# Layer norm's 1/std also written to a PSUM bank, from which VectorE's product with the mean reads it

## The chip, the cores and the metric

The kernel runs on one core of one Trainium2 chip. The metric is the time of one execution on the device, in microseconds, as the median of several runs. The kernel before was run three times: 496.25, 497.08 and 499.43 us, so its median is 497.08 us.

## The reference

There are 3125 tokens of 256 values and 50000 edges, sorted by destination. The reference is a graph convolution with a residual, followed by a mixture of six experts with a residual:

```python
x = x + gnn(layernorm(x), edges, W, bias, gamma, beta)
x = x + ffn(layernorm(x), router weights, expert weights)
```

where, shortened,

```python
def _layernorm(x, axis=-1, eps=1e-05):
    m = jnp.mean(x, axis=axis, keepdims=True)
    v = jnp.var(x, axis=axis, keepdims=True)
    return (x - m) / jnp.sqrt(v + eps)
```

The graph part multiplies the normalised rows by W, sums them over the edges with degree scales, normalises each column over all tokens, applies relu and adds the input. In the expert part a router (256 to 128 to 6, with relu and softmax) picks two experts per token, and the two expert outputs (three layers of 256 by 256) are summed with the softmax of their two weights. The change touches the second layer norm, the one ahead of the router and the experts.

## The kernel before

The tokens lie in 25 tiles of 128 partitions (NT = 25). The program has two blocks. The first (up to L715) does the first layer norm and the sums over the edges, and takes about half of the time. The second (from L856) takes its result and has three stages.

The first stage of it is a ring over groups of four tiles: seven groups (GROUPS = 7, L807), six of four tiles and one of a single tile. For group g, TensorE transposes the columns of the graph part back to rows (L1341, banks 0 to 2). VectorE adds them to the residual `xx` (L1170), takes mean and variance of each row (L1173, L1175, L1177) into `mv2`. ScalarE takes the square root of variance plus epsilon into `rstd2` (L1017). VectorE, in its next turn, makes the reciprocal in place (L1162), and from it and the mean the shift `nm2` = -mean * 1/std (L1163). ScalarE then writes the normalised tile, x * rstd2 + nm2, to `ybuf` under the name `ftok` (L1000), from where SyncE stores it to `f_d` in HBM. TensorE transposes it (L1352, banks 3 and 4), ScalarE copies that to SBUF (L1006), TensorE multiplies with the router's first matrix (L1363, banks 5 and 6), ScalarE applies relu (L1013), TensorE multiplies with the second matrix (L1369). VectorE adds the router's bias to the logits (L1138) and finds the two largest (L1145, L1148, L1152, L1153). L1152 is a minimum of two tensors in SBUF.

The order of the work is written out by hand on every engine. ScalarE's loop (L987) does, in turn g, the columns' relu (L983, in the first turns), L1000 of group g-1, L1006 of group g-2, L1013 of group g-3 and L1017 of group g. VectorE's loop (L1155) does L1138 of group g-5, L1162 and L1163 of group g-1, L1170 to L1177 of group g, and L1145 to L1153 of group g-5. TensorE's loop (L1330) does L1341 of group g, L1352 of g-2, L1363 of g-3, L1369 of g-4. The engines meet by semaphores: `t_s2` says that the square root is ready, `t_v2` that `rstd2` and `nm2` are. The helper `link` (L1095) makes VectorE wait for the end of the instruction that it wraps.

Meanwhile GpSimd splits the expert weights, 18 matrices, each into a high part by a copy (L926) and a low part by a subtraction (L928), both from SBUF to SBUF with 512 elements per partition. SyncE loads the weights and stores `f_d` (L866 to L871).

The second stage makes the slot tables that sort tokens by expert (VectorE L1187 to L1240). The third stage is the loop over units of 384 tokens (GpSimd gathers at L941 and scatters at L950, TensorE's products at L190), and the final sums. Bank 7, which the change uses, is written by TensorE only from L1395 on, behind the slot tables, and by the expert products (L1432). No DMA and no queue of SyncE or GpSimd stands between the changed lines.

Of the kernel before, what the change touches and what calls it, by code (L numbers as in the profile page):

```python
# [23 lines left out]
ALU = mybir.AluOpType  # L24
# [55 lines left out]
def build(nc, x, src, dst, W, bias, gamma, beta, rw1, rb1, rw2, rb2, w1, b1, w2, b2, w3, b3, out):  # L80
    ctx, ctx1, ctx2 = ExitStack(), ExitStack(), ExitStack()
    with ctx:
        def sb(name, shape, dt, scope=ctx):
            return scope.enter_context(nc.sbuf_tensor(name, shape, dt))

        def ps(name, shape, scope=ctx, dt=fp32):
            return scope.enter_context(nc.psum_tensor(name, shape, dt))

        def sem(name):
            return ctx.enter_context(nc.semaphore(name))  # L90
# [510 lines left out]
        def _(pe):  # L601
# [91 lines left out]
            with pe.If(general > 0):  # L693
# [19 lines left out]
                with pe.Fori(0, NGX) as g:  # L713
# [12 lines left out]
        st6b, mv2, rstd2 = sb("st6b", [P, NT, 6], fp32, ctx2), sb("mv2", [P, NT, 2], fp32, ctx2), sb("rstd2", [P, NT], fp32, ctx2)  # L726
# [34 lines left out]
        nm2 = sb("nm2", [P, NT], fp32, ctx2)  # L761
        bank = [ps(f"bank{i}", [P, 512], ctx2) for i in range(8)]
# [22 lines left out]
        t_var2, t_v2, t_s2, t_f, t_ft, t_fh = (sem("ln_var_ready"), sem("ln_scale_ready"), sem("ln_std_ready"), sem("f_ready"), sem("f_transposed"),  # L785
                                             sem("f_columns_ready"))
# [24 lines left out]
        def tiles_of(g):  # L811
            return 4 if g < NG else 1
# [279 lines left out]
        def _(dve):  # L1092
            chain = [0]

            def link(ins):  # L1095
                chain[0] += 1
                ins.then_inc(t_dve, 1)
                dve.wait_ge(t_dve, chain[0])
# [34 lines left out]
            def shifted_logits(q):  # L1133
                ts = slice(4 * q, 4 * q + tiles_of(q))
                dve.wait_ge(t_lg, q + 1)
                if q == 0:
                    dve.wait_ge(t_w, 16 * 4)
                link(nc.vector.tensor_tensor(lg[:, ts, 0:NEXP], bank[5 + q % 2][:, 0:8 * tiles_of(q)].rearrange("p (t e) -> p t e", e=8)[:, :, 0:NEXP],  # L1138
                                             rb2b[:].unsqueeze(1).to_broadcast([P, tiles_of(q), NEXP]), ALU.add))
                dve.sem_inc(t_lgb, 1)  # L1140

            def largest(q):

                for t in range(4 * q, 4 * q + tiles_of(q)):
                    last = nc.vector.max(top[:, t, :], lg[:, t, :])  # L1145
                link(last)
                for t in range(4 * q, 4 * q + tiles_of(q)):
                    last = nc.vector.max_index(top_no[:, t, :], top[:, t, :], lg[:, t, :])  # L1148
                link(last)

                at = slice(4 * q, 4 * q + tiles_of(q))
                nc.vector.tensor_tensor(both[:, 0, at], top_no[:, at, 0], top_no[:, at, 1], ALU.min)  # L1152
                link(nc.vector.tensor_tensor(both[:, 1, at], top_no[:, at, 0], top_no[:, at, 1], ALU.max))  # L1153

            for g in range(GROUPS + 1):  # L1155
                if g >= 5:
                    shifted_logits(g - 5)
                if 1 <= g <= GROUPS:

                    dve.wait_ge(t_s2, g)  # L1160
                    ts = slice(4 * (g - 1), 4 * (g - 1) + tiles_of(g - 1))
                    link(nc.vector.reciprocal(rstd2[:, ts], rstd2[:, ts]))  # L1162
                    nc.vector.scalar_tensor_tensor(nm2[:, ts], mv2[:, ts, 0], -1.0, rstd2[:, ts], ALU.mult, ALU.mult).then_inc(t_v2, 1)  # L1163
                if g < GROUPS:
                    for j in range(tiles_of(g)):
                        t = 4 * g + j

                        dve.wait_ge(t_tr, min(NT, t - t % 2 + 2))
                        src_ = bank[t // 2 % 3][:, D * (t % 2):D * (t % 2) + D]
                        nc.vector.tensor_tensor(xx[:, t, :], xx[:, t, :], src_, ALU.add).then_inc(t_x1, 1)  # L1170
                        if j >= 1:
                            dve.wait_ge(t_x1, t)
                            nc.vector.bn_stats(st6b[:, t - 1, :], xx[:, t - 1, :])  # L1173
                    dve.wait_ge(t_x1, t + 1)
                    link(nc.vector.bn_stats(st6b[:, t, :], xx[:, t, :]))  # L1175
                    for j in range(tiles_of(g)):
                        last = nc.vector.bn_aggr(mv2[:, 4 * g + j, :], st6b[:, 4 * g + j, :])  # L1177
                    last.then_inc(t_var2, 1)
                if g >= 5:
                    largest(g - 5)  # L1180
# [309 lines left out]
```

## Time and profile before

| | before |
|---|---|
| median of three runs | 497.08 us (496.25 to 499.43) |
| profiled execution | 495.43 us |
| its span, from the first to the last instruction | 493.5 us |
| mean granted TensorE clock | 0.931 of full speed |
| TensorE busy | 388.8 us (79%) |
| VectorE busy | 333.0 us (67%) |
| ScalarE busy | 288.5 us (58%) |
| GpSimd busy | 154.6 us (31%) |

Busy time is a share of the whole span and an average over stages with different limits. In the rows further down PE is TensorE's matmul side, DVE is VectorE, ACT is ScalarE, POOL is GpSimd and SP is SyncE; a "q" behind the name is that engine's queue. Names are the program's, without buffer numbers, so `bank` is any of the eight PSUM banks, `rstd` is `rstd2` and `nm` is `nm2`.

### The profile page before, as it was taken

Reading aid. Unit: us, or ns where it says so; the run is one execution under the profiler, and the core shown is the slowest. Engines: PE = TensorE matmul, PEld = TensorE weight load, DVE = VectorE, ACT = ScalarE, POOL = GpSimd, SP = SyncE. Lnnn points to the kernel's source line nnn. Section 1 sums busy time; section 2 is a strip of 40 time slices with the busy share of each in tenths; the row PEclk is TensorE's granted clock in tenths of the full one; section 3 lists DMA queues with packets and bytes.
Section 4 is the critical chain, followed back from the end, with each engine's and each line's share of the span. In section 5 each row is a group of like instructions: output and inputs, shape, how many; then the busy total and the mean of one; then the engine's idle time right before and its main releaser. Section 6 shows DMA issues by size and latency. Waiting matters only on the chain.

```text
span 493.5 us, 9206 instructions
## 1 busy us (share of the span) xinstructions
PE 388.8 (79%) x3027; PEld 327.9 (66%) x3028; DVE 333.0 (67%) x1011; ACT 288.5 (58%) x589; POOL 154.6 (31%) x175
## 2 busy tenths in 40 slices
PE   0027989999999999999658664899999999989400
PEld 0014667777787787778556543689999999879400
DVE  6999987766866877763287859555666665545643
ACT  4689545655656656442088633167667766746813
POOL 1500000000000000000068920566777777776500
PEclk9999999999999999999958975899999999999955
DMA  8705000000000000000049500576777777677769
GB/s 291 158 3 200 0 1 1 2 1 1 2 1 2 0 1 1 1 2 1 6 144 320 172 11 1 179 241 222 248 272 253 249 245 257 234 231 252 215 217 308
DMA packets 39159, 61.10 MB, mean 124 GB/s; under 512 B 9043, under 2 KB 23863, under 8 KB 38982
## 3 DMA queue, kind: packets, MB, share of 16 engines
q1 hardware_dynamic: 32612, 41.38, 25.2%
q0 software_dynamic: 5792, 15.89, 10.6%
q10 hardware_dynamic: 706, 3.20, 1.8%
q8 instruction: 27, 0.44, 0.4%
q14 instruction: 22, 0.18, 0.1%
HBM read 25.97 MB, written 14.56 MB: 82 GB/s over the span
## 4 chain that ended last, share of the span: by engine, by line
PE 23%; DVE 6%; POOL 6%; ACT 5%; DMA 5%; issue 4%; SPq 1%; POOLq 0%; ACTq 0%; DVEq 0%
PE bank L190 18%; POOL frows L941 3%; POOL y_d L950 2%; DMA frows<-f_d,gidx_all 2%; ACT ybuf L1000 2%; PE bank L1404 2%; DMA yrows<-y_d 2%; PE bank L1363 1%; DMA y_d<-ybuf,sidx_all 1%; ACT agg L983 1%; ACT yrows L1088 1%; DVE agg L1222 1%; DVE xx L1170 1%; SPq L899 1%; ACT r L1006 1%
## 5 line engine op out<-in xcount | busy, mean ns | idle before, releaser
L651 PE MATMUL psZ<-C,xs 128*128 128x320 f16 (+1 forms) x1000 | 157.2, 299 | 5.1 <-ACT C L320 4.1
L320 ACT ACTIVATE C<-psC 128x500 f16<-128x500 f32 (+1 forms) x157 | 91.7, 589 | 78.2 <-PE psC L623 76.4
L651 PEld LDWEIGHTS psZ<-C,xs 128*128 128x128 f16 x1000 | 92.5, 99 | 33.3 <-ACT C L320 5.7
L462 DVE TENSOR_TENSOR oh_lo<-iota_h,kT 128x512 f16<-128x512 f16 x157 | 65.6, 418 | 23.0 <-PE psC L623 22.0
L915 POOL IOTA lane_i<- 128x128 int32 x1 | 0.2, 235 | 220.3 <-POOLq L717 220.3
L941 POOL DMA_INDIRECT frows<-f_d,gidx_all x57 | 55.3, 970 | 43.0 <-DVE gidx_all L1238 25.9
L623 PE MATMUL psC<-oh_key,oh_lo 128*128 128x125 f16 x625 | 63.1, 229 | 6.5 <-DVE oh_key L463 6.0
L463 DVE TENSOR_TENSOR oh_key<-key_no,kT 128x512 f16<-128x512 f16 x157 | 65.3, 416 | 0.0
L950 POOL DMA_INDIRECT y_d<-ybuf,sidx_all x57 | 56.8, 996 | 25.5 <-issue 14.3
L623 PEld LDWEIGHTS psC<-oh_key,oh_lo 128*128 128x128 f16 x625 | 47.5, 102 | 21.5 <-DVE oh_key L463 7.6
L1052 ACT ACTIVATE h2h<-bank,b12u 128x384 fp32r<-128x384 f32 x38 | 22.2, 584 | 35.6 <-PE bank L190 35.4
L1053 ACT ACTIVATE bank<-bank,b12u 128x384 f32<-128x384 f32 x76 | 41.6, 547 | 0.0
L190 PE MATMUL bank<-wh,h2h 128*128 x114 | 33.8, 297 | 1.9 <-issue 1.9
L1281 DVE TENSOR_TENSOR h1l<-bank,h1h 128x384 fp32r<-128x384 f32 x38 | 21.2, 558 | 20.4 <-ACT bank L1053 20.4
L1281 DVE TENSOR_TENSOR h2l<-bank,h2h 128x384 fp32r<-128x384 f32 x38 | 21.2, 557 | 16.8 <-ACT bank L1053 16.4
L1293 DVE TENSOR_TENSOR ybuf<-bank,b3b 128x512 f32<-128x512 f32 (+1 forms) x38 | 19.4, 553 | 19.1 <-DMA y_d<-ybuf,sidx_all 6.9
L190 PE MATMUL bank<-wh,h2l 128*128 x114 | 32.2, 283 | 0.0
L190 PE MATMUL bank<-wl,h2h 128*128 x114 | 32.2, 283 | 0.0
L190 PE MATMUL bank<-h1h,w12h 128*128 128x384 f32 x76 | 25.6, 337 | 1.1 <-DVE h1l L1281 1.1
L190 PE MATMUL bank<-fuh,w12h 128*128 128x384 f32 x76 | 25.5, 335 | 0.2 <-DVE ful L1276 0.2
L1276 DVE TENSOR_TENSOR ful<-bank,fuh 128x384 fp32r<-128x384 f32 x38 | 19.4, 552 | 9.0 <-ACT fuh L1046 8.6
L190 PE MATMUL bank<-fuh,w12l 128*128 128x384 f32 x76 | 25.4, 335 | 0.0
(236 smaller groups left out, 784.8 us busy)
## 6 DMA issues: line engine op xcount, KB each, us to landing
w12h<-wh SPq DMA_DIRECT2D x38, 256.0 KB, 3.0
w12l<-wl SPq DMA_DIRECT2D x38, 256.0 KB, 3.2
wraw<-in_L_ffn_expert_w SPq DMA_DIRECT2D x18, 256.0 KB, 4.4
f_d<-ybuf SPq DMA_DIRECT2D x6, 512.0 KB, 3.9
xx<-in_x ACTq DMA_DIRECT2D x4, 640.0 KB, 7.5
agg<-y_d SPq DMA_DIRECT2D x4, 640.0 KB, 5.2
yrows<-y_d SPq DMA_DIRECT2D x4, 640.0 KB, 6.3
out<-xx SPq DMA_DIRECT2D x4, 640.0 KB
```

Source lines behind the costliest of these rows:

```text
L190: last = nc.tensor.matmul(into, a, b, start=(n == 0), stop=(n == len(terms) - 1))
L320: nc.scalar.activation(C[:, g % 2, :, FILL * RW * f:FILL * RW * f + RW * wins].rearrange("p h (j r) -> p h j r", r=RW), psC[fill_no(g, f) ...
L462: nc.vector.tensor_tensor(into[0], nos[0].to_broadcast([P, FILL, runs[0], REP]), lo_.to_broadcast([P, FILL, runs[0], REP]), ALU.is_equal)
L463: nc.vector.tensor_tensor(into[1], nos[1].to_broadcast([P, FILL, runs[1], REP]), key_.to_broadcast([P, FILL, runs[1], REP]), ALU.is_equal) ...
L623: last = nc.tensor.matmul(psC[n % 4][:, KEYS * j:KEYS * j + KEYS], oh_lo[:, r, j, :], oh_key[:, r, j, 0:KEYS], start=True, stop=True)
L651: ins = nc.tensor.matmul(psZ[h][:, 0:n], xs[:, p, i, P * h:P * h + P], C[:, g % 2, i, 0:n], start=(p == 0 and i == 0), stop=(p == 1 and i ...
L941: gp.indirect_dma_start(out=frows[:, X, j, :], out_offset=None, in_=f_d[:, :], in_offset=bass.IndirectOffsetOnAxis(ap=gidx_all[:, UT * v + ...
L950: gp.indirect_dma_start(out=y_d[:, :], out_offset=bass.IndirectOffsetOnAxis(ap=sidx_all[:, UT * v + j:UT * v + j + 1], axis=0), in_=ybuf[: ...
L1052: nc.scalar.activation(hb[layer][0][:, m, 0:UN], src_, ACT.Relu, bias=b)
L1053: nc.scalar.activation(src_, src_, ACT.Relu, bias=b).then_inc(u_r[layer], 1)
L1276: nc.vector.tensor_tensor(ful[:, m, 0:UN], bank[m][:, 0:UN], fuh[:, m, 0:UN].bitcast(fp32), ALU.subtract).then_inc(u_fl, 1)
L1281: nc.vector.tensor_tensor(hb[layer][1][:, m, 0:UN], bank[2 + 2 * layer + m][:, 0:UN], hb[layer][0][:, m, 0:UN].bitcast(fp32), ALU.subtract ...
```

## The change

In each of the seven groups VectorE takes the reciprocal of the standard deviation twice: first into columns of PSUM bank 7, then, as before, in place in `rstd2`. The wait of `link` stands behind the first. The product with the mean reads its second input from the bank and not from `rstd2`. ScalarE reads `rstd2` as before.

```diff
@@ -1159,8 +1159,10 @@
 
                     dve.wait_ge(t_s2, g)
                     ts = slice(4 * (g - 1), 4 * (g - 1) + tiles_of(g - 1))
-                    link(nc.vector.reciprocal(rstd2[:, ts], rstd2[:, ts]))
-                    nc.vector.scalar_tensor_tensor(nm2[:, ts], mv2[:, ts, 0], -1.0, rstd2[:, ts], ALU.mult, ALU.mult).then_inc(t_v2, 1)
+
+                    link(nc.vector.reciprocal(bank[7][:, ts], rstd2[:, ts]))
+                    nc.vector.reciprocal(rstd2[:, ts], rstd2[:, ts])
+                    nc.vector.scalar_tensor_tensor(nm2[:, ts], mv2[:, ts, 0], -1.0, bank[7][:, ts], ALU.mult, ALU.mult).then_inc(t_v2, 1)
                 if g < GROUPS:
                     for j in range(tiles_of(g)):
                         t = 4 * g + j
```

## Rows read from the trace of the kernel before

**Rows 1.** The page: span, and granted clock in 40 equal slices, in tenths.

```profile
span 493.5 us, 9206 instructions
...
PEclk9999999999999999999958975899999999999955
```

**Rows 2.** Chain of waits, 259 to 300 us: shares by line, and one piece.

```profile
by line: ACT ybuf L1000 17.7%; PE bank L1363 13.3%; issue 12.2%; ACT r L1006 6.1%; PE bank L1369 5.9%; DVE nm L1163 5.1%; PE bank L1352 4.0%; DVE top_no L1148 3.8%; DVE xx L1170 3.2%; DVE st6b L1173 2.5%; PE bank L1378 2.5%; ACT f_odd L1006
...
277.52 1.27 DVE nm L1163
```

**Rows 3.** Waits, 245 to 312 us: total us, times, longest us.

```profile
ACT ybuf L1000 <- DVE nm L1163: 5.5, 5, 3.3
```

**Rows 4.** VectorE's timeline: start us, us, engine, line, operation, [idle before <-releaser].

```profile
262.74 0.16 DVE L1163 SCALAR_TENSOR_TENSOR nm<-mv,rstd 128x4 f32<-128x4 f32 x1
...
266.98 0.33 DVE L1163 SCALAR_TENSOR_TENSOR nm<-mv,rstd 128x4 f32<-128x4 f32 x1
...
271.39 0.30 DVE L1163 SCALAR_TENSOR_TENSOR nm<-mv,rstd 128x4 f32<-128x4 f32 x1
...
275.72 1.14 DVE L1152 TENSOR_TENSOR both<-top_no 128x4 f16<-128x4 uint32 x1
...
276.98 0.18 DVE L1138 TENSOR_TENSOR lg<-bank,rb2b 128x24 f32<-128x24 f32 x1
277.30 0.18 DVE L1162 RECIPROCAL rstd<-rstd 128x4 f32<-128x4 f32 x1
277.52 1.26 DVE L1163 SCALAR_TENSOR_TENSOR nm<-mv,rstd 128x4 f32<-128x4 f32 x1
```

**Rows 5.** GpSimd's timeline, same columns.

```profile
263.41 0.61 POOL L926 CAST wh<-wraw 128x512 fp32r<-128x512 f32 x1 [1.43 <-DMA wraw<-in_L_ffn_expert_w]
...
275.58 1.26 POOL L928 TENSOR_TENSOR wl<-wraw,wh 128x512 fp32r<-128x512 f32 x1
276.79 0.63 POOL L926 CAST wh<-wraw 128x512 fp32r<-128x512 f32 x1
277.50 1.26 POOL L928 TENSOR_TENSOR wl<-wraw,wh 128x512 fp32r<-128x512 f32 x1
```

**Rows 6.** The executions of L1163: duration ns min/median/max, first and last start.

```profile
L1163 DVE SCALAR_TENSOR_TENSOR nm<-mv,rstd x7: 162/295/1264, 254.1 to 282.8; 128x4 f32<-128x4 f32 x6, 128x1 f32<-128x1 f32 x1
```

**Rows 7.** VectorE's timeline in the first layer norm.

```profile
17.27 0.16 DVE L421 RECIPROCAL rstd<-rstd 128x5 f32<-128x5 f32 x1
17.46 0.17 DVE L422 TENSOR_SCALAR rstd<-rstd 128x5 f32<-128x5 f32 x1
17.54 0.16 DVE L423 SCALAR_TENSOR_TENSOR nmr<-mv,rstd 128x5 f32<-128x5 f32 x1
```

**Rows 8.** Groups by shape, VectorE, 240 to 345 us: busy us, mean ns | idle before.

```profile
L1138 DVE TENSOR_TENSOR lg<-bank,rb2b 128x24 f32<-128x24 f32 x6 | 1.1, 178 | 4.8 <-PE bank L1369 4.7
...
L1251 DVE TENSOR_TENSOR gate<-e,gate 128x25 f32<-128x25 f32 x1 | 0.2, 178 | 0.0
```

**Rows 9.** The page's costliest groups: busy us, mean ns | idle before, releaser.

```profile
L1052 ACT ACTIVATE h2h<-bank,b12u 128x384 fp32r<-128x384 f32 x38 | 22.2, 584 | 35.6 <-PE bank L190 35.4
L1053 ACT ACTIVATE bank<-bank,b12u 128x384 f32<-128x384 f32 x76 | 41.6, 547 | 0.0
```

**Rows 10.** TensorE's timeline, columns as in VectorE's.

```profile
274.91 1.06 PE L1352 MATMUL bank<-identf,ybuf 128*128 128x128 f32 x8 [0.49 <-ACT f_odd L1006]
277.36 1.96 PE L1363 MATMUL bank<-f_odd,rw1s 128*128 128x512 f32 x4 [1.39 <-DVEq L1140]
279.15 0.95 PE L1369 MATMUL bank<-rw2s,r 128*128 128x6 f32 x8
282.00 1.65 PE L1352 MATMUL bank<-identf,ybuf 128*128 128x128 f32 x8 [1.89 <-ACT r L1006]
283.45 3.02 PE L1363 MATMUL bank<-r,rw1s 128*128 128x512 f32 x4
```

**Rows 11.** One stretch: length, busy us of PE PEld DVE ACT POOL, PEclk, DMA, GB/s.

```profile
282.50:283.00 0.50, 0.50 (x4) 0.50 (x3) 0.32 (x2) 0.11 (x1) 0.50 (x2) 0.50 0.97 346
```

## The prediction

> **What bounds the kernel now.** I began with the page. The span is 493.5 us and the profiled execution took 495.43 us, so 1.93 us lie around the span; the median of the runs is 497.08 us, 1.65 us above the profiled one. The line of the granted clock shows where the middle stage is: all nines in the aggregation before it, then slices at 5, 8, 9, 7, 5, 8, and nines again in the expert units [rows 1]. The change sits in that middle stage, from about 254 to 283 us, where VectorE, ScalarE and TensorE pass groups of four token tiles round a ring.
>
> Next the chain of waits for 259 to 300 us: the largest shares of this stretch are ScalarE's normalisation (L1000, 17.7%) and TensorE's router product (L1363, 13.3%), but the changed scale instruction (L1163) has 5.1%, most of it one piece of 1.27 us [rows 2]. The waits agree: ScalarE waited for L1163 five times, 5.5 us in total, 3.3 us at the longest [rows 3]. So this small instruction is on the path that sets the end, in five of its seven executions.
>
> Then VectorE's timeline. L1163 works on 4 elements per partition. It took 0.16 us at 262.74, but 0.33, 0.30 and 1.26 us at 266.98, 271.39 and 277.52 [rows 4]. GpSimd's timeline says why: at 262.74 GpSimd is idle (its next instruction, at 263.41, follows 1.43 us of idleness), while the L1163 that began at 277.52 ends at 278.78, and GpSimd's subtraction that began at 277.50 ends at 278.76. The minimum instruction at 275.72 (L1152, also two inputs from SBUF) ends at 276.86; the GpSimd subtraction under it ends at 276.84 [rows 4, 5]. VectorE waits for GpSimd's running instruction. The reciprocal (one input) at 277.30 ran its 0.18 us inside the GpSimd copy that ran from 276.79 to 277.42, and the addition at 276.98 (one input in a PSUM bank, one in SBUF) ran in 0.18 us beside it too [rows 4, 5]. So what blocks is a pair of SBUF inputs, and one input in PSUM escapes it.
>
> The Trainium skill ("SBUF — State Buffer", Who interferes with whom) says this as a lock: a VectorE instruction with two SBUF inputs and a GpSimd instruction that reads SBUF exclude each other, and the second to come waits for the whole of the first. By that rule the changed L1163, with one SBUF input left, never waits; the trace agrees at 276.98, and no row shows this very instruction with a PSUM input.
>
> **The change, part by part.** It adds one reciprocal per group (7 groups), sends the first one's result to a PSUM bank, and turns the second input of L1163 to that bank. No wait is added: the one wait after the first reciprocal stays, and behind it stand the second reciprocal and L1163, for which ScalarE waits.
>
> (a) The stalls. L1163's seven executions run from 162 ns to 1264 ns, median 295 [rows 6]. With 0.16 as the price of a free one, the four in rows 4 lose 0, 0.17, 0.14 and 1.10 us; the last dominates. All go.
>
> (b) The second reciprocal. The first layer norm has the same shape: reciprocal, wait, an instruction independent of L1163's counterpart, then that counterpart. Start to start they are 0.19 and 0.08 us [rows 7]. Today L1163 starts 0.22 us after its reciprocal [rows 4]. So the added instruction costs 0.08 us per group, nothing hides it in the groups where ScalarE waits, and over five such groups that is 0.4 us at most; in a group whose stall ended with GpSimd's instruction it comes out of the stall.
>
> (c) PSUM in place of SBUF. Reading: an addition of 24 elements with a PSUM input takes 178 ns, a product of 25 elements with both in SBUF takes 178 ns [rows 8], so I take 0. Writing by VectorE is nowhere in this trace. The nearest row is ScalarE's, 547 ns into a bank against 584 into SBUF [rows 9], so the lower bound is -0.04 us; for the upper bound I take the price of a whole dependent step, the 0.22 us from the reciprocal to L1163 [rows 4]. I use 0, since ScalarE's rows are the nearer ones. Both bounds times five waiting groups: -0.2 to +1.1 us.
>
> The Trainium skill ("VectorE: DVE Perf Modes", The TRN2 errata) speaks against the change here: it gives a PSUM source a fixed cost of 120 cycles at 0.96 GHz against 58 for an SBUF source, and I estimate 0.065 us per group and 0.3 us over five from it. The two 178 ns rows do not bear it out for a two-input instruction [rows 8].
>
> Now group by group. Group 2 (262.74) had no stall and ScalarE waits: +0.08. Group 3: -0.17 + 0.08 = -0.09. Group 4: -0.14 + 0.08 = -0.06. Together -0.07 when L1152 is reached at 275.72, so it starts at 275.65, after GpSimd's subtraction began at 275.58 and still ends when that ends, at 276.86 [rows 4, 5]: the 0.07 are lost. What follows is the real term: the reciprocal at 277.30, L1163 0.30 later at 277.60, ending at 277.76 and not 278.78. That is 1.10 - 0.08 = 1.02 us earlier, and ScalarE, which stood idle 3.3 us for it [rows 3], starts L1000 1.02 us earlier. TensorE had run dry at 280.10 and started its transposes at 282.00, ended by ScalarE's copy [rows 10], so they start 1.0 us earlier as well. Group 6 lost about 0.1 at most and gains as much as it pays. GpSimd's weight split sets nothing here: no GpSimd line is among the shares of the chain in this stretch [rows 2]. VectorE's tail after this is a serial chain to the gathers and the unit loop, which shift as a whole.
>
> Sum: -1.02, rounded to -1.0. Against its own time, 495.43 becomes 494.4 us; against the median 497.08, **496.1 us**. Either way 0.2%, and about 1% is what a measurement of this kernel can tell from no change.
>
> **The rivals.** *The clock holds (-2.7).* After TensorE's idle 1.89 us the granted clock is 0.50 (the level of 1.2 GHz) in 282.50 to 283.00 [rows 11]. The eight transposes at 282.00 then take 1.65 us against 1.06 for those at 274.91, and the four products at 283.45 take 3.02 against 1.96 for those at 277.36 [rows 10]: 0.59 + 1.06 = 1.65 us for the low level. The change cuts that idle time to 0.9 us, and the idle time of 1.39 us ahead of 277.36 was followed by products at full speed. If the clock stays up the sum is -1.0 - 1.7 = -2.7: 494.4 us. Against it: low activity on either side of the gap remains, and the clock may fall all the same; if it falls at the same time while the work is earlier, part is saved (about -1.5).
>
> *The gain is absorbed (0).* In another execution GpSimd stands elsewhere under VectorE's instructions, and the stall that L1163 gives up falls to L1152, the next with two SBUF inputs; or no long stall met L1163 in the first place. For it: L1152 lost 1.0 us here and pins everything before it. Against it: in group 5 L1163 comes after L1152, and ScalarE takes the gain directly. 497.1 us.
>
> *Slower: the round trip through PSUM.* If a write to the bank is seen only after the 0.22 us bound, each waiting group pays 0.22 + 0.08 = 0.30 us, five times 1.5 us. It decides once that price passes 1.02/5 = 0.20 us per group in all. If, in addition, L1163 seldom stalls in the timed executions, nothing is set against it: 497.08 + 1.5 = 498.6 us. For it: no VectorE write to PSUM is in the trace; against it, rows 8 and 9.
>
> **How the numbers follow.** Stall gone, clock falls as before: 0.5 (495.4 to 496.8). Clock holds: 0.2. Absorbed: 0.2. Slower through PSUM: 0.1. The range goes from 494.0, just under the clock rival, to 498.2, which leaves the worst of the slower case out. Every case is under 0.6% from 497.08, so the chance within 1% is 0.96, with 0.02 on each side for what I have not seen.
>
> **What would show it.** In the profile after: all seven L1163 near 0.16 us whatever GpSimd does; the second reciprocal starting 0.20 us after the first and L1163 0.08 us after that; L1152's stalls still there; ScalarE's wait for L1163 in group 5 shorter by about 1 us. A clock at full level between 282 and 286 would show the first rival. L1163 still above 0.25 us beside GpSimd would break (a); a start of more than 0.35 us between first reciprocal and L1163 would break (b) or (c).

## The result and the profile after

The changed kernel takes 492.9 us (median of 19 runs, 490.22 to 496.76) against 496.25 us for the kernel before, timed beside it (19 runs, 493.11 to 500.99). The medians lie 3.35 us apart; the ratio estimated from all these runs is 0.994, with a 95% interval of 0.9921 to 0.996: 0.6% or 3.0 us faster (2.0 to 3.9). The forecast was 0.2% or 1.0 us, in a range of 494.0 to 498.2 us, so the sign was right, the size was missed by a factor of three, and the time lies under the range. 0.8 us of the distance to the forecast time is the kernel before itself, whose median over 19 runs is 496.25 and not 497.08.

The page of the changed kernel, for its profiled execution of 493.55 us:

```profile
span 491.7 us, 9213 instructions
...
PEclk9999999999999999999966985899999999999955
```

The span is 1.8 us shorter than in [rows 1]. VectorE's timeline in group 5, from the minimum L1152 to the addition behind the product (now L1165; the reciprocals are L1163 and L1164):

```profile
278.00 0.35 DVE L1152 TENSOR_TENSOR both<-top_no 128x4 f16<-128x4 uint32 x1
...
278.79 0.19 DVE L1163 RECIPROCAL bank<-rstd 128x4 f32<-128x4 f32 x1
279.01 0.18 DVE L1164 RECIPROCAL rstd<-rstd 128x4 f32<-128x4 f32 x1
279.10 0.13 DVE L1165 SCALAR_TENSOR_TENSOR nm<-mv,bank 128x4 f32<-128x4 f32 x1
279.15 0.41 DVE L1172 TENSOR_TENSOR xx<-xx,bank 128x256 f32<-128x256 f32 x1
```

GpSimd's timeline beside it, a copy and a subtraction:

```profile
277.72 0.61 POOL L926 CAST wh<-wraw 128x512 fp32r<-128x512 f32 x1
278.41 1.27 POOL L928 TENSOR_TENSOR wl<-wraw,wh 128x512 fp32r<-128x512 f32 x1
```

The product of 279.10 began and ended inside the subtraction that began at 278.41, and took 0.13 us where it took 1.26 [rows 4]. The second reciprocal starts 0.22 us after the first and the product 0.09 us after that. And L1152, at 278.00, lost 0.2 us and not 1.0: it met the second half of a copy (277.72 to 278.33) and not the start of a subtraction. All executions of the product, min/median/max in ns:

```profile
L1165 DVE SCALAR_TENSOR_TENSOR nm<-mv,bank x7: 125/127/135, 255.0 to 283.4; 128x4 f32<-128x4 f32 x6, 128x1 f32<-128x1 f32 x1
```

Against 162/295/1264 in [rows 6], none waits. ScalarE's wait for it, in 245 to 312 us:

```profile
ACT ybuf L1000 <- DVE nm L1165: 3.5, 5, 1.5
```

It was 5.5 us in total and 3.3 at the longest [rows 3], so the longest is 1.8 us shorter and not the 1 us that the prediction expected. TensorE's timeline:

```profile
278.84 1.96 PE L1365 MATMUL bank<-f_odd,rw1s 128*128 128x512 f32 x4 [0.60 <-DVEq L1140]
...
282.45 1.07 PE L1354 MATMUL bank<-identf,ybuf 128*128 128x128 f32 x8 [0.86 <-ACT r L1006]
283.35 1.88 PE L1365 MATMUL bank<-r,rw1s 128*128 128x512 f32 x4
```

and the stretch that stands beside [rows 11], PEclk third from the right:

```profile
282.50:283.00 0.50, 0.50 (x5) 0.50 (x6) 0.00 (x0) 0.50 (x2) 0.50 (x1) 1.00 0.99 354
```

The idle time ahead of group 5's transposes (282.45) is 0.86 us and was 1.89; the clock is 1.00 (the level of 2.4 GHz) and was 0.50; the eight transposes take 1.07 us and took 1.65, the four products 1.88 and took 3.02 [rows 10]. So the profile of the changed kernel shows the first rival as well as the stall's end.

One thing runs against it. The changed kernel's first profile had the clock at the low level in group 0's router products, where the profile before had it at the high one (four such products took 1.88 us there at 263.35, the eight transposes ahead of them 1.06 us). TensorE's timeline after:

```profile
263.25 1.94 PE L1354 MATMUL bank<-identf,ybuf 128*128 128x128 f32 x8 [1.24 <-ACT r L1006]
264.99 3.29 PE L1365 MATMUL bank<-r,rw1s 128*128 128x512 f32 x4
```

That is 1.4 us more for the products and 0.9 us more for the transposes in this profile of the changed kernel. The low level came there in profiles of either kernel (below), so times of whole profiles are not to be compared here. What can be compared is cut out of them: from the start of one group's first reciprocal to the next mark.

### The profile page after: what moved, and what is told of

It is laid out like the page before. It is cut to its first block and busy times, and to the rows that moved or that the text cites. A ratio compares the mean times of both kernels' runs of the same rounds, so it can differ in the third digit from the quotient of the medians.

```text
span 491.7 us, 9213 instructions
## 1 busy us (share of the span) xinstructions
PE 388.3 (79%) x3027; PEld 327.4 (67%) x3028; DVE 331.6 (67%) x1018; ACT 288.4 (59%) x589; POOL 154.3 (31%) x175
## 5 line engine op out<-in xcount | busy, mean ns | idle before, releaser
L190 PE MATMUL bank<-h1l,w12h 128*128 128x384 f32 x76 | 25.5, 335 | 0.0
```

Of the source, the lines that this page charges most:

```text
L190: last = nc.tensor.matmul(into, a, b, start=(n == 0), stop=(n == len(terms) - 1))
```

## The experiments

The marks are G4 and G5, the start of the first reciprocal in groups 4 and 5, and the first gather of GpSimd (before: 271.18, 277.30 and 312.30 us; after: 273.53, 278.79 and 311.05). "Stalls" are the durations of L1152 and of the product in group 5.

| kernel | G4 to G5 | G5 to gather | stalls | ratio to before, 95% interval |
|---|---|---|---|---|
| before | 6.12 | 35.00 | 1.14, 1.26 | 1 |
| before, second profile | 6.10 | 33.32 | 1.13, 1.27 | one run |
| before, third profile | 6.11 | 34.98 | 1.14, 1.26 | one run |
| changed | 5.26 | 32.26 | 0.35, 0.13 | 0.994 (0.9921 to 0.996) |
| changed, second profile | 5.36 | 32.27 | 0.45, 0.13 | one run |
| changed, third profile | 5.12 | 32.28 | 0.21, 0.13 | one run |
| e1 extra reciprocal | 6.12 | 34.85 | 1.14, 1.20 | 0.9993 (0.9968 to 1.0018) |
| e2 no GpSimd reads, before | 5.01 | 32.20 | 0.17, 0.16 | 0.9916 (0.9885 to 0.9948) |
| e3 no GpSimd reads, changed | 5.07 | 32.28 | 0.17, 0.13 | 0.9898 (0.986 to 0.9935) |
| e5 before, kept busy | 6.11 | 33.29 | 1.14, 1.26 | 0.9972 (0.9945 to 0.9999) |
| e6 changed, kept busy | 5.08 | 32.27 | 0.17, 0.13 | 0.9914 (0.9884 to 0.9944) |
| e7 changed, minimum once | 4.79 | 32.06 | none, 0.13 | 0.9926 (0.9891 to 0.996) |
| e8 before, minimum once | 4.87 | 32.43 | none, 0.59 | 0.9959 (0.9929 to 0.9989) |
| e9 no PSUM, one tensor input | 5.42 | 34.31 | 0.17, 0.58 for four | 0.9997 (0.997 to 1.0024) |
| e10 changed, both edits | 4.80 | 32.07 | none, 0.13 | 0.9927 (0.9904 to 0.9949) |
| e11 changed, product late | 5.35 | 35.30 | 0.44, 0.14 | 1.0026 (1.0003 to 1.0049) |
| e12 before, more work | 7.35 | 33.29 | 1.04, 1.26 | 1.0018 (0.9993 to 1.0043) |
| e13 changed, more work | 6.31 | 32.46 | 0.76, 0.13 | 0.9974 (0.9944 to 1.0005) |

### Is it GpSimd's reads?

**e1** adds the PSUM reciprocal and leaves the product on SBUF:

```diff
-                    link(nc.vector.reciprocal(rstd2[:, ts], rstd2[:, ts]))
+                    nc.vector.reciprocal(bank[7][:, ts], rstd2[:, ts])
+                    link(nc.vector.reciprocal(rstd2[:, ts], rstd2[:, ts]))
```

> The kernel before with one part of the change alone: a reciprocal into the PSUM bank is added, but the product with the mean still reads both inputs from SBUF. Port theory (the product waits for GpSimd's running instruction because both inputs are in SBUF): the stalls stay, L1163's counterpart still shows durations up to about 1.2 us beside GpSimd, and the time is 0 to +0.4 us against before, ratio 1.000 to 1.001. A theory that the gain came from the extra instruction's shift in time or from anything but the PSUM input: a gain of about 3 us here too, ratio 0.994.

Ratio 0.9993. VectorE's timeline in e1, L1152 and the product of group 5:

```profile
278.21 1.14 DVE L1152 TENSOR_TENSOR both<-top_no 128x4 f16<-128x4 uint32 x1
...
280.07 1.20 DVE L1164 SCALAR_TENSOR_TENSOR nm<-mv,rstd 128x4 f32<-128x4 f32 x1
```

Both stalls are there, 1.14 and 1.20 us. The instruction by itself brings nothing and costs nothing that can be measured (interval 0.9968 to 1.0018); the gain needs the product's input.

**e2** and **e3** take GpSimd's reads away from the kernel before and from the changed one. The experts' weights are left out (filled with constants):

```diff
-                    nc.gpsimd.tensor_copy(wh[:, e, layer], wraw[:, e, layer]).then_inc(t_wh, 1)
+                    nc.gpsimd.memset(wh[:, e, layer].bitcast(fp32), 0.01).then_inc(t_wh, 1)
...
-                    last = nc.gpsimd.tensor_tensor(wl[:, e, layer], wraw[:, e, layer], wh[:, e, layer].bitcast(fp32), ALU.subtract)
+                    last = nc.gpsimd.memset(wl[:, e, layer].bitcast(fp32), 0.0)
```

> The kernel before, with GpSimd's copies and subtractions of the expert weights replaced by fills of the same tensors, which write SBUF and read none; the experts' products are left without their weights. Port theory: no execution of the product with the mean is above 0.2 us, the minimum L1152 also near 0.17, and the time falls by what all stalls cost, 3 to 5 us (ratio 0.990 to 0.994). Clock theory (the gain came from TensorE's level alone, which falls by chance): the durations fall but the time by 1 us or less.

> The changed kernel with the same fills in place of GpSimd's reads; the experts' products are left without their weights. Port theory: with no stall to remove, the change only adds 0.08 us per group, so this is 0 to 0.5 us slower than the same edit on the kernel before, about level with it. If PSUM or the extra instruction brought a gain by itself, this one is 2 to 3 us faster than the same edit on the kernel before.

Ratios 0.9916 and 0.9898, their intervals overlapping. The product's executions in e2, still with both inputs in SBUF:

```profile
L1163 DVE SCALAR_TENSOR_TENSOR nm<-mv,rstd x7: 159/162/164, 254.6 to 282.3; 128x4 f32<-128x4 f32 x6, 128x1 f32<-128x1 f32 x1
```

Seven out of seven at 0.16 us. One of those that ran beside a fill, from VectorE's timeline and GpSimd's:

```profile
273.04 0.16 DVE L1163 SCALAR_TENSOR_TENSOR nm<-mv,rstd 128x4 f32<-128x4 f32 x1
```

```profile
272.79 0.53 POOL L928 MEMSET wl<- 128x512 f32 x1
```

In the cut from G4 to the gather e2 has 37.21 us and e3 37.35: with nothing to wait for, the change costs 0.14 us over two groups, 0.07 each, as reckoned (0.08). That is one profile of each, but it agrees with the 0.09 us read above. Two things limit the pair. A fill takes 0.53 us where the copy takes 0.61 and the subtraction 1.27, so GpSimd works less as well as reading nothing: only three of the seven products in e2 (at 254.65, 268.80 and 273.04) ran beside a fill, and group 5's ran while GpSimd was idle. And the gain of e2 contains L1152's stall besides the product's. That the pair of SBUF inputs is what waits rests on e2 together with e1 (both inputs in SBUF, stalls kept) and the changed kernel (one input in PSUM, beside a running subtraction, no stall).

**e9** reaches one tensor input without PSUM, by an instruction per tile with 1/std as a scalar:

```diff
-                    nc.vector.scalar_tensor_tensor(nm2[:, ts], mv2[:, ts, 0], -1.0, rstd2[:, ts], ALU.mult, ALU.mult).then_inc(t_v2, 1)
+                    for t in range(4 * (g - 1), 4 * (g - 1) + tiles_of(g - 1)):
+                        last = nc.vector.tensor_scalar(nm2[:, t:t + 1], mv2[:, t, 0:1], -1.0, rstd2[:, t:t + 1], ALU.mult, ALU.mult)
+                    last.then_inc(t_v2, 1)
```

> The kernel before, with the product with the mean split into one instruction per tile (4 per group), whose only tensor input is the mean, with -1 and 1/std as scalars, 1/std from a pointer into SBUF. No PSUM, no second reciprocal. Port theory: none of these waits for GpSimd, so the gain is like that of the change, ratio 0.993 to 0.996 (about 0.2 us per group for the three more instructions against 0.08). If the PSUM bank itself mattered, no gain: ratio about 1.000. If a scalar pointer counts as a second input from SBUF, the stalls stay as before.

The ratio is 0.9997; the expected gain (0.993 to 0.996) did not come. The executions, in ns:

```profile
L1164 DVE TENSOR_SCALAR nm<-mv,rstd x25: 202/205/216, 255.0 to 283.8; 128x1 f32<-128x1 f32 x25
```

None waits (202 to 216 ns), as the port theory had it. So the stall goes without a PSUM bank too, and this scalar of one element, read from SBUF by a pointer, did not act as a second input. But four take 0.58 us where the free product takes 0.16, 0.42 us per group and not the 0.2 that I had expected. Over five groups that is an estimated 2.1 us, and in group 5 TensorE's idle time is 1.20 us, where the changed kernel has 0.86. TensorE's timeline in e9:

```profile
282.94 1.15 PE L1354 MATMUL bank<-identf,ybuf 128*128 128x128 f32 x8 [1.20 <-ACT r L1006]
283.89 3.54 PE L1365 MATMUL bank<-r,rw1s 128*128 128x512 f32 x4
```

The four products took 3.54 us: here the clock fell.

### What does TensorE's clock add?

**e5** keeps TensorE busy in the kernel before, where it stood idle for 1.89 us; **e6** does it in the changed kernel with 6 in place of 14:

```diff
+                if g == GROUPS:
+                    pe.wait_ge(t_x1, 24)
+                    for _ in range(14):
+                        nc.tensor.matmul(bank[1][:, 0:2 * P], identf[:].bitcast(fp16)[:, 0:P], identf[:].bitcast(fp16), start=True, stop=True)
```

> The kernel before, with 14 throwaway matmuls of 256 columns (about 0.11 us each at full level, 1.5 us) into a free bank where TensorE stood idle for 1.9 us ahead of group 5's transposes. The stall of the product with the mean stays. Theory of two parts (the stall's 1.0 us and, because TensorE's idle time shrinks from 1.9 to 0.9 us, the clock that no longer falls, 1.65 us): the clock stays at full level in the router products that follow, and the time falls by 1 to 1.7 us, ratio 0.9965 to 0.998, not the whole 0.994. Theory that the stalls alone make the 3 us (the profiled execution just met short ones): ratio 1.000 here.

> The changed kernel with 6 such throwaway matmuls in its idle time of 0.86 us at the same place. Theory of two parts: the clock mostly held there already, so next to nothing is left to gain, ratio to before 0.993 to 0.995, as the change alone. If the clock still fell in many executions of the changed kernel, 0.991 to 0.993.

e5 has 0.9972, in the range that the theory of two parts gave, and G5 to the gather fell from 35.00 to 33.29, by 1.71 us against 1.65 reckoned. TensorE's timeline in e5:

```profile
282.07 1.69 PE L1347 MATMUL bank<-identf 128*128 128x256 f16 x14
284.10 1.06 PE L1356 MATMUL bank<-identf,ybuf 128*128 128x128 f32 x8 [0.34 <-ACT r L1006]
285.00 1.88 PE L1367 MATMUL bank<-r,rw1s 128*128 128x512 f32 x4
```

The stalls are whole, 1.14 and 1.26 us in the table, and the products take 1.88 us. e6 has 0.9914, under the range for a clock that mostly held (0.993 to 0.995) and in the one for a clock that still falls in many executions (0.991 to 0.993). Its interval reaches into both and overlaps that of the change alone, so the times don't choose. In the cut from G5 on its profile has 32.27 against 32.26, so there the throwaway matmuls changed nothing.

**e11** goes the other way. The changed kernel gets 1.0 us of VectorE's own work ahead of group 5's product, with no wait for GpSimd:

```diff
                     nc.vector.reciprocal(rstd2[:, ts], rstd2[:, ts])
+                    if g == 6:
+                        for i in range(3):
+                            nc.vector.bn_stats(spent[:, i, :], xx[:, 0, :])
```

> The changed kernel with three throwaway statistics of 256 elements (0.33 us apart, 1.0 us) ahead of group 5's product with the mean, in the place of the stall that the change removed, without any wait for GpSimd. Theory of two parts: the product is 1.0 us late, TensorE's idle time ahead of group 5's transposes grows from 0.86 to about 1.9 us, the clock falls, and from group 5's reciprocal to the first gather it is 32.3 + 1.0 + 1.65 = 34.9 us as in the kernel before (35.0); ratio to before 0.998 to 1.000. If the late product cost only itself: 33.3 us, ratio 0.996.

VectorE's timeline in e11, then TensorE's:

```profile
278.29 1.05 DVE L1167 BATCH_NORM_STATS2 spent<-xx 128x6 f32<-128x256 f32 x3
279.26 0.14 DVE L1168 SCALAR_TENSOR_TENSOR nm<-mv,bank 128x4 f32<-128x4 f32 x1
```

```profile
282.62 1.24 PE L1357 MATMUL bank<-identf,ybuf 128*128 128x128 f32 x8 [1.84 <-ACT r L1006]
283.65 3.44 PE L1368 MATMUL bank<-r,rw1s 128*128 128x512 f32 x4
```

The idle time grew to 1.84 us, the products took 3.44 us, and from G5 to the gather it is 35.30 us: 1.0 us of delay cost 3.0. The ratio, 1.0026, is above what I expected (0.998 to 1.000), so the whole gain of the change is gone and perhaps more; what the more would be, the cut doesn't show (40.65 us from G4 to the gather, 39.4 to 41.1 in the kernel before).

### Why is L1152 short after the change?

**e7** and **e8** take the minimum and maximum out of the groups, in the changed kernel and in the one before:

```diff
-                at = slice(4 * q, 4 * q + tiles_of(q))
-                nc.vector.tensor_tensor(both[:, 0, at], top_no[:, at, 0], top_no[:, at, 1], ALU.min)
-                link(nc.vector.tensor_tensor(both[:, 1, at], top_no[:, at, 0], top_no[:, at, 1], ALU.max))
...
                 largest(q)
+            nc.vector.tensor_tensor(both[:, 0, :], top_no[:, :, 0], top_no[:, :, 1], ALU.min)
+            link(nc.vector.tensor_tensor(both[:, 1, :], top_no[:, :, 0], top_no[:, :, 1], ALU.max))
```

> The changed kernel with the minimum and maximum of the two chosen experts (L1152, L1153), the other instructions in the ring with two inputs from SBUF, taken out of the groups and done once for all 25 tiles behind the last group. Port theory: L1152's stall (0.35 to 1.14 us, ahead of group 5's reciprocal) goes too, and 14 small instructions with their waits become 2 of 25 elements. Ratio to before 0.989 to 0.992, 1 to 2 us under the changed kernel. If that stall only filled time in which VectorE waits anyway: 0.993 to 0.995.

> The kernel before with the same edit: minimum and maximum once behind the ring, the product with the mean as before. Port theory: one of the two stalls of group 5 is gone, the product's is left and falls elsewhere in GpSimd's cycle: ratio 0.994 to 0.998. If the product is where the time is won and the minimum is hidden, 0.999 to 1.000.

e8 has 0.9959, in its range: without L1152 in front of it, group 5's product lost 0.43 us and not 1.10. So L1152's stall is not hidden, and it decides where the product arrives. TensorE's clock stayed up in this profile as well, behind an idle time of 1.22 us. e7 has 0.9926, between its two ranges; the cut from G4 to the gather is 36.85 against 37.52. **e10**, the changed kernel with this edit and the throwaway matmuls:

> The changed kernel with minimum and maximum once behind the ring and the 6 throwaway matmuls. From group 4's reciprocal to the first gather the changed kernel's profile has 37.52 us, with the minimum moved 36.85, with the matmuls 37.35. Theory that the stalls and the clock are all there is to win here: 36.7 to 36.9, ratio to before 0.989 to 0.992, no further step down. If the two edits add up beyond that: under 36.5.

36.87 us in the cut, nothing beyond e7, as expected; the ratio of 0.9927 is just above the range that I had given. All three stand 0.1 to 0.3% under the changed kernel with overlapping intervals, so none is shown to beat it.

**e12** and **e13** put 0.67 us of VectorE's own work ahead of L1152 in group 5 (two statistics, as in e11):

> The kernel before with two throwaway statistics of 256 elements (0.67 us in all) ahead of group 5's choice of experts, on VectorE's path to the minimum L1152. In three profiles of the product from SBUF, L1152 took 1.14 us each time, and group 4's reciprocal to group 5's was 6.12 us each time. Theory of a lock of phase (the stalled product of group 4 ends with a GpSimd instruction, and L1152 comes a fixed 4.0 us later, always just behind the start of a subtraction): the extra 0.67 us are swallowed by L1152's stall, which is 0.47 us now, and the distance stays 6.1 us. If the stall falls by chance: 6.1 + 0.67 = 6.8 us, or any value.

> The changed kernel with the same two throwaway statistics. The distance from group 4's reciprocal to group 5's was 5.26 us with a stall of 0.35 us in L1152, 5.08 with none. Theory of the lock: nothing swallows the work, 5.08 + 0.67 = 5.75 us at least, plus whatever stall L1152 meets. If VectorE had slack there: 5.1 to 5.3 us.

In e12 the distance was 7.35 us, which neither theory had. VectorE's timeline in e12, the products of groups 4 and 5 and L1152 between them:

```profile
272.80 0.98 DVE L1163 SCALAR_TENSOR_TENSOR nm<-mv,rstd 128x4 f32<-128x4 f32 x1
...
278.45 1.04 DVE L1152 TENSOR_TENSOR both<-top_no 128x4 f16<-128x4 uint32 x1
...
280.15 1.26 DVE L1163 SCALAR_TENSOR_TENSOR nm<-mv,rstd 128x4 f32<-128x4 f32 x1
```

Here group 4's product took 0.98 us, in the profiles of the kernel before itself 0.29 to 0.30, and the extra work was not swallowed: 6.12 + 0.67 + 0.68 for group 4's product - 0.10 for L1152 make 7.37. So the form in which I had put the lock, that L1152 comes always at the same place, is wrong as soon as the work between is changed. In e13 it was 6.31 us: 5.08 + 0.67 and 0.6 for L1152's stall of 0.76, which the expectation allowed for. TensorE's timeline, first in e12, then in e13, shows the four router products of group 3, which wait for VectorE and so start later with this added work:

```profile
279.99 3.65 PE L1366 MATMUL bank<-f_odd,rw1s 128*128 128x512 f32 x4 [1.94 <-DVEq L1140]
```

```profile
279.59 1.95 PE L1368 MATMUL bank<-f_odd,rw1s 128*128 128x512 f32 x4 [1.65 <-DVEq L1140]
```

The clock fell behind 1.94 us of idle time and stayed up behind 1.65.

**e14** to **e17** are further profiles of the two kernels themselves.

> The kernel before, profiled once more. Theory of a pair of stalls: the product's stalls in groups 3 and 4 tie VectorE to GpSimd's cycle, so L1152 comes just behind the start of a subtraction (1.0 to 1.14 us), and group 5's product comes just as the next subtraction starts and loses all of it (1.2 to 1.26 us). Group 4's reciprocal to the first gather: about 41 us. Rival, chance: L1152 and the product anywhere between 0.16 and 1.3 us, 38 to 41 us.

> As for the second look at the kernel before: by the theory of the pair of stalls 1.0 to 1.14 us and 1.2 to 1.26 us again; by chance, other values.

> The changed kernel, profiled once more. By the same theory nothing ties VectorE to GpSimd ahead of group 5, so L1152's stall there is whatever the phase of this execution gives, under 1.0 us in most, the product is 0.13 us, and from group 4's reciprocal to the first gather it is 37.3 to 38.3 us with TensorE's clock up in group 5's products. Rival, that the first profile of the changed kernel was a lucky one: L1152 1.1 us and 38.5 us or more, with the clock down.

> As for the second look at the changed kernel: 37.3 to 38.3 us by the theory, 38.5 us or more by the rival.

VectorE's timeline in the second profile of the kernel before, the products of groups 3 and 4, L1152, and group 5's product:

```profile
268.85 1.09 DVE L1163 SCALAR_TENSOR_TENSOR nm<-mv,rstd 128x4 f32<-128x4 f32 x1
...
274.01 0.30 DVE L1163 SCALAR_TENSOR_TENSOR nm<-mv,rstd 128x4 f32<-128x4 f32 x1
...
278.33 1.13 DVE L1152 TENSOR_TENSOR both<-top_no 128x4 f16<-128x4 uint32 x1
...
280.11 1.27 DVE L1163 SCALAR_TENSOR_TENSOR nm<-mv,rstd 128x4 f32<-128x4 f32 x1
```

and in the third profile:

```profile
269.20 0.86 DVE L1163 SCALAR_TENSOR_TENSOR nm<-mv,rstd 128x4 f32<-128x4 f32 x1
...
274.14 0.29 DVE L1163 SCALAR_TENSOR_TENSOR nm<-mv,rstd 128x4 f32<-128x4 f32 x1
...
278.46 1.14 DVE L1152 TENSOR_TENSOR both<-top_no 128x4 f16<-128x4 uint32 x1
...
280.25 1.26 DVE L1163 SCALAR_TENSOR_TENSOR nm<-mv,rstd 128x4 f32<-128x4 f32 x1
```

with GpSimd's timeline beside it:

```profile
278.32 1.26 POOL L928 TENSOR_TENSOR wl<-wraw,wh 128x512 fp32r<-128x512 f32 x1
...
280.23 1.26 POOL L928 TENSOR_TENSOR wl<-wraw,wh 128x512 fp32r<-128x512 f32 x1
```

Group 3's product waits for as long as it has to: 0.33 us [rows 4], 1.09 and 0.86. From its end on VectorE runs in step with GpSimd, and what follows is the same to 0.01 us in all three: 0.30, 1.14, 1.26. L1152 comes 0.14 to 0.15 us behind the start of a subtraction, is let go at its end, and the product comes 0.01 to 0.02 us behind the start of the next. e1, e5 and e12, whose products also read SBUF, show 1.14 and 1.20, 1.14 and 1.26, 1.04 and 1.26. The changed kernel in three profiles has 0.35, 0.45 and 0.21 us for L1152, e6 has 0.17, e9 0.17, e11 0.44, e13 0.76: they differ, and all are short of 1.04. That the stalled products make L1152's place is the reading that fits these thirteen profiles; no run holds one product's stall and removes another's. Nor is it shown that without them a long one never comes: in the next turn L1152 took 0.96 and 0.97 us in the second and third profile of the changed kernel, where it cost nothing that G5 to the gather shows (32.27 and 32.28 us, against 32.26 with 0.39).

The expectations for the changed kernel held (37.63 and 37.40 us from G4 to the gather). For the kernel before both stalls came as expected, but the second profile has 39.42 us there and not about 41.

TensorE's timeline in the second profile of the kernel before shows why:

```profile
279.96 3.60 PE L1363 MATMUL bank<-f_odd,rw1s 128*128 128x512 f32 x4 [1.38 <-DVEq L1140]
...
284.60 1.07 PE L1352 MATMUL bank<-identf,ybuf 128*128 128x128 f32 x8 [0.20 <-ACT r L1006]
285.50 1.88 PE L1363 MATMUL bank<-r,rw1s 128*128 128x512 f32 x4
```

There the clock was down one group of products earlier, at 279.96, under the product's stall, and G5 to the gather is 33.32 us and not 35.0, the same as with the clock held up in e5 (33.29), so it cost nothing there. It was up again for the transposes at 284.60 and the products behind them. e12 has the same sequence and 33.29 us.

## Why the prediction was wrong

**What bounds the kernel, and the cause of the stalls: right.** The product is on the path, it waits for GpSimd's running instruction because both inputs are in SBUF, and an input in a bank ends that. Seven of seven executions at 125 to 135 ns, with e1 and e2, show it. The Trainium skill's rule ("SBUF — State Buffer", Who interferes with whom) held in both directions: by that rule a GpSimd instruction that only writes, as a fill does, doesn't hold VectorE up. The trace of e2 agrees, 0.16 us for the three products that ran beside fills.

**(b) the second reciprocal: right.** 0.09 us from it to the product against 0.08, and 0.07 per group in the pair e2 and e3.

**(c) PSUM in place of SBUF: right within its bounds.** The reciprocal into the bank takes 0.19 us and the next starts after 0.22, as in SBUF. The product takes 0.13 us and not 0.16, so reading from the bank is 0.03 us cheaper. By the higher fixed cost of a PSUM source in the Trainium skill ("VectorE: DVE Perf Modes", The TRN2 errata) it would have been 0.065 us dearer, by the prediction's estimate; this kernel's rows don't show it. The slower rival did not come, and nor did the one in which L1152 takes the stall over: L1152 took 0.21 to 0.45 us and not 1.14.

**(a) the stall of group 5: right.** It went from 1.26 to 0.13 us, and e5, which keeps it and holds the clock up, stands 1.02 us above the changed kernel between G5 and the gather (33.29 against 32.27), the 1.02 of the sum.

**The step that failed first: "GpSimd's subtraction began at 275.58 and still ends when that ends, at 276.86 [rows 4, 5]: the 0.07 are lost."** I moved L1152 by 0.07 us along one profile, with GpSimd held in place. In the same way the sum took group 3's stall at the 0.17 us of that profile, where the two others have 0.93 and 0.70. But L1152's place behind the subtraction goes, as the repeated profiles have it, with the stalled products of the groups before. With these gone it was not 0.07 us earlier but somewhere else in GpSimd's cycle. The runs show 5.12 to 5.36 us from G4 to G5 against 6.10 to 6.12: 0.86 us, where the sum had nothing.

**The step that failed second: the choice of the likeliest case, "stall gone, clock falls as before".** I priced the clock at 1.65 us (35.00 less 33.32 or 33.29 is 1.68 or 1.71) and gave its rival 0.2. It held in all three profiles of the changed kernel and in e3, e6, e7, e10 and e13, and it fell on the transposes and products there in two of three of the kernel before, in e1, and in e11 with its 1.84 us of idle time. Behind 0.79 to 0.86 us of idle time at that place it never fell; at 1.20 it fell in e9 and not in e8, whose TensorE was idle 1.22 us; at 1.84 and 1.89 it fell in four profiles of four. My own row, of an idle time of 1.39 us followed by products at full speed [rows 10], spoke for the rival, and 0.2 was too little. But the length of the idle time alone doesn't decide: ahead of group 3's products the clock fell behind 1.38 us in the second profile of the kernel before and stayed up behind 1.38 to 1.39 in four others and behind 1.65 in e13. What does decide stays open.

The three profiles of each kernel add up to the measurement. From group 0's first reciprocal to the first gather the means are 59.13 us (58.43, 58.61, 60.36) before and 55.97 (56.32, 55.92, 55.67) after: 3.16 us less, the timed difference being 3.0. Of it 2.16 us lie behind G5 (the stall's 1.02, and the clock in two of three profiles), 0.86 us between G4 and G5 (L1152), and 0.14 us ahead of G4. Set beside the sum's 1.02, that leaves 0.86 for L1152, 1.14 for the clock and 0.14. The last holds two things that go against each other. Group 3's stall is gone: with the clock down early, group 0 to G4 takes 19.19 and 19.27 us before and 18.80, 18.29 and 18.27 after. And the clock was up from about 262 us on in the kernel before in one profile of three (17.31 us), in the changed kernel in none; e6 and e10, changed kernels, had it up and 17.22. Whether the change has any part in that early level stays open; it makes much of the spread of the times.

## What to carry to other kernels

A VectorE instruction of four elements can lose over a microsecond to a large GpSimd instruction, if it has two inputs in SBUF; look for small instructions whose durations vary, and put one input in PSUM where the instruction for that costs as little as the second reciprocal here, 0.07 to 0.09 us. Where an engine waits for another's running instruction, it leaves that wait in step with it, and as long as the work behind it is the same, the next waits may repeat with it: don't price them by moving one instruction along one profile, but ask what put it there, and profile the kernel three times. And when a delay opens or closes an idle time of TensorE of 1 to 2 us, the clock behind it can be worth more than the delay: 1.0 us cost 3.0 between G5 and the gather in e11.

## What the hardware showed unexpectedly

- Two stalls in a row repeated to 0.01 us in three executions of one kernel, in which group 3's product had taken 0.33, 1.09 and 0.86 us: 1.14, 1.13, 1.14 and 1.26, 1.27, 1.26 us.
- A product of four elements with one input in PSUM took 125 to 135 ns, with both in SBUF 159 ns at the least (e2).
- Four instructions of one element with a scalar from a pointer into SBUF took 0.58 us, 202 to 216 ns each; they did not wait for GpSimd.
